# Graph network kernel: keys for five batches at once, one weighted one-hot operation, 116 batches and 61 chunks, and odd units' one-hots on ScalarE

### Which function is being tuned?

```python
h = jnp.maximum(_layernorm(x), 0.0)
h0 = h @ W + b
x = x + segment_sum(edge_weight[:, None] * h0[src], dst, 12500)
h = jnp.maximum(_layernorm(x), 0.0)
sums = segment_sum(edge_attr, src, 12500)
counts = segment_sum(ones, src, 12500)
v_e = sums / maximum(counts, 1.0)[:, None]
out = batchnorm(relu(concat([h, v_e, global_attr[batch]]) @ W1 + b1))
out = batchnorm(relu(out @ W2 + b2))
out = batchnorm(relu(out @ W3 + b3))
x = x + out
```

### What was edited?

- Keys and their transposes are made for five batches (90 tiles) at once; the weights are split into their three parts before the transpose, and the parts stay in PSUM (`aT_ps[:, 2:5]`).
- The three `wlo` operations of a tile become one `scalar_tensor_tensor` over 128 x 384, with the factors read from PSUM.
- 116 batches and 61 chunks (before 99 and 79). The loop has 115 batches with exactly five rank steps each; two of the five stand among the batch's tiles, three among its row products. Fifty rank steps, before 25, stand ahead of the loop. No batches follow it.
- 492 pairs (before 500), nine per chunk in a loop of 54 chunks, six chunks behind it; six load buffers and six one-hot buffers. ScalarE makes the one-hots of odd pairs as relu(1 - |i - x|), in eight activations of 128 columns and one of 1,024.

```diff
-CA = 79
+CA = 61
-BI = 4
-NI = CS // UB - 1
+BI = 5
+NI = CS // UB - 2
+TB = BI * TA
-NP = 500
-LR = 4
-NL = 31
-PPC = (NP - LR) // (2 * NL)
+NL = 27
+LR = 6
+PPC = 9
+NP = 2 * NL * PPC + LR
+PR = 6
...
-        cuts = [2 * KS + (NR - 2 * KS) * i // NG for i in range(NG + 1)]
+        cuts = [2 * KS + (2 * NR - 2 * KS) * i // NG for i in range(NG + 1)]
...
-            with act.Fori(0, CA // 2) as i:
-                weigh(2 * i, 0, i + 1)
-                weigh(2 * i + 1, 1, i + 1)
-            weigh(CA - 1, 0, CA // 2 + 1)
+            def odd_pair(p, j, rounds):
+
+                q = j % LR
+                act.wait_ge(s_ld[q], 16 * rounds)
+                nc.scalar.activation(nprel[:, j // 2 % 2, :], ld[:, q, :, D], ACT.Identity, bias=bases2[:, ds(p, 1)], scale=-1.0)
+                nc.scalar.drain()
+                act.wait_ge(s_pa, p)
+                for t in range(UT):
+                    nc.scalar.activation(poh[:, j % PR, t * P:(t + 1) * P], iota_f[:, :], ACT.Abs,
+                                         bias=nprel[:, j // 2 % 2, t:t + 1])
+                nc.scalar.drain()
+                nc.scalar.activation(poh[:, j % PR, :], poh[:, j % PR, :], ACT.Relu, bias=ones[:, 0:1],
+                                     scale=-1.0).then_inc(s_oha, 1)
+
+            act.wait_ge(s_pt, 1)
+            weigh(0, 0, 1)
+            with act.Fori(0, NL) as i:
+                for j in range(0, 2 * PPC, 2):
+                    odd_pair(2 * PPC * i + j + 1, j + 1, 2 * PPC // LR * i + (j + 1) // LR + 1)
+                    if j == PPC - 1:
+                        weigh(2 * i + 1, 1, i + 1)
+                weigh(2 * i + 2, 0, i + 2)
...
-            def tiles(b, before=None):
+            def tiles(b, j, before=None, late=None):
 
                 for k in range(TA):
+                    if late is not None and k in (5, 11):
+                        late(KS * j + KS - (2 if k == 5 else 1))
+                    t = j * TA + k
                     dve.wait_ge(s_ap, 2 * (TA * b + k) + 2)
-                    V.tensor_scalar(khot[:, k % 2, :], iota_k[:, :], acol[:, k:k + 1], None, ALU.is_equal)
-                    for n in range(3):
-                        last = V.tensor_scalar(wlo[:, k % 2, n, :], iota_b[:, :], acol[:, TA + k:TA + k + 1],
-                                               aw_f[:, n, k:k + 1], ALU.is_equal, ALU.mult)
-                    last.then_inc(s_kh, 1)
+                    V.tensor_scalar(khot[:, k % 2, :], iota_k[:, :], acol[:, t:t + 1], None, ALU.is_equal)
+                    V.scalar_tensor_tensor(out=wlo[:, k % 2, :, :], in0=iota_b[:, :].unsqueeze(1).broadcast_to([P, 3, P]),
+                                           scalar=acol[:, TB + t:TB + t + 1], in1=aT_ps[:, 2:5, t:t + 1].broadcast_to([P, 3, P]),
+                                           op0=ALU.is_equal, op1=ALU.mult).then_inc(s_kh, 1)
...
             with dve.Fori(0, NI) as i:
-                k = NR * i + NR
+                k = NR * i + 2 * NR
                 for j in range(BI):
                     b = BI * i + j + 1
-                    keys(b, (j + 1) % 2, 2 * i + (j + 1) // 2 + 1)
-                    for n in range(steps[j], steps[j + 1]):
-                        rank(k + n, n, n // KS, freed=16 * T * i + 16 * T)
-                        if n == steps[j]:
-                            columns(b)
-                    tiles(b, b - 1)
+                    if j == 2:
+                        keys(i + 2, TB)
+                    def ranks(n):
+                        rank(k + n, n, n // KS, freed=16 * T * i + 32 * T)
+
+                    for n in range(KS * j, KS * j + KS - 2):
+                        ranks(n)
+                        if n == 0:
+                            columns(i + 1, b, BI)
+                    tiles(b, j, b - 1, ranks)
...
-            def tiles(b, before=None):
+            def tiles(b, before=None, late=None):
                 for k in range(TA):
+                    if late is not None and k in (8, 14):
+                        late(KS - (2 if k == 8 else 1))
                     pe.wait_ge(s_kh, TA * b + k + 1)
```

More of the change, by code:

```diff
@@ L64 @@
 assert HU * HV >= B and HT % ST == 0
-assert CS * T == TT and TT * P == E and EG + NB * TA * P == E and RA <= P and NB == BI * NI + 3
-assert UB * (NI + 1) == CS and NP - LR + 1 >= NU + B - 1 and 2 * NL < CA and NP == 2 * NL * PPC + LR
-assert 2 * PPC % LR == 0 and CA % 2 == 1
+assert CS * T == TT and TT * P == E and EG + NB * TA * P == E and RA <= P and NB == BI * NI + 1 and TB <= P
+assert UB * (NI + 2) == CS and UB == BI and NP - LR + 2 >= NU + B - 1 and 2 * NL + 6 < CA
+assert 2 * PPC % LR == 0 and 2 * PPC % PR == 0 and PR % 2 == 0 and CA % 2 == 1 and PPC % 2 == 1
 def gnn_kernel(nc, x, src, dst, ea, ew, w0, b0, gattr, w1, b1, w2, b2, w3, b3, g1, bt1, g2, bt2, g3, bt3, out):
@@ L202, in gnn_kernel @@
         cnt_s = sb("cnt_s", [P, B])
[L204 to L211, removed]
+        arow_i = sb("arow_i", [TB, 3, P], i32)
+        ahl_i = sb("ahl_i", [TB, 2, P], i32)
+        arow = sb("arow", [TB, 5, P])
+        aw_b = sb("aw_b", [TB, P], bf16)
+        abase_i = sb("abase_i", [TB, 1], i32)
+        abase = sb("abase", [TB, 1])
+        abatch = sb("abatch", [TB, BI])
+        batch_of = sb("batch_of", [TB, BI])
+        acol = sb("acol", [P, 2 * TB])
+        pj_i = sb("pj_i", [P, 1], i32)
+        pj_f = sb("pj_f", [P, 2])
+        nprel = sb("nprel", [P, 2, UT])
         khot = sb("khot", [P, 2, KEY], bf16)
@@ L261, in gnn_kernel @@
         MT_all = bank(5, RA)
[L262 to L265, removed]
+        small_ps = PS[:, 3 * 512 + 448:3 * 512 + 464]
+        M_ps = PS[0:RA, 3 * 512 + 128:3 * 512 + 192]
+        aT_ps = bank(6, 5 * TB).rearrange("p (n t) -> p n t", t=TB)
+        ab_ps = PS[0:RA, 6 * 512 + 5 * TB:6 * 512 + 5 * TB + BI]
         aw_ps = bank(3, P, D)
@@ L439, in _ @@
             load_chunk(1, 1)
-            for b in range(2):
-                for n in range(3):
-                    a = tile_v[n][b * TA:(b + 1) * TA, :]
-                    sp.dma_start(arow_i[:, b, n, :], a.bitcast(i32) if n == 2 else a).then_inc(s_al[b], 16)
+            for n in range(3):
+                a = tile_v[n][0:TA, :]
+                sp.dma_start(arow_i[0:TA, n, :], a.bitcast(i32) if n == 2 else a).then_inc(s_al, 16)
             sp.wait_ge(s_vb, 1)
@@ L451, in _ @@
             for i in range(NG):
+                if 0 < i <= UB:
+                    refill(UB + i - 1, i - 1, 1)
                 sp.wait_ge(s_Hs, i + 2)
@@ L462, in _ @@
                         sp.dma_start(bases[:, :], base_d.rearrange("(o c) f -> o (c f)", o=1).broadcast_to([P, 2 * RB])).then_inc(s_bl, 16)
[L464 to L468, removed]
+            load_batches(1, 1, BI)
+            with sp.Fori(0, NI - 1) as i:
+                load_batches(i + 2, BI * i + BI + 1, BI)
                 for j in range(BI):
[L470 to L473, removed]
+                    refill(UB * i + 2 * UB + j, j, i + 2)
+            load_batches(NI + 1, NB - BI, BI)
+            for j in range(BI):
+                refill(UB * NI + UB + j, j, NI + 1)
             sp.wait_ge(s_pt, 1)
             for q in range(UB):
-                sp.wait_ge(s_sc[q], 16 * T * (NI + 1))
+                sp.wait_ge(s_sc[q], 16 * T * (NI + 2))
             def load_unit(p, q):
@@ L573, in gather @@
                         in_offset=bass.IndirectOffsetOnAxis(ap=gsrc_i[:, q, t:t + 1], axis=0)).then_inc(s_g[q], 16)
-            with pool.Fori(0, NI + 1) as i:
+            with pool.Fori(0, NI + 2) as i:
                 for q in range(UB):
                     scatter(UB * i + q, q)
-            pool.wait_ge(s_sc[0], 16 * T * (NI + 1))
-            pool.wait_ge(s_sc[1], 16 * T * (NI + 1))
+            pool.wait_ge(s_sc[0], 16 * T * (NI + 2))
+            pool.wait_ge(s_sc[1], 16 * T * (NI + 2))
             pool.wait_ge(s_Ho[0], 16 * 4)
@@ L628, in _ @@
                 transposed_h(i, hT1[:, 0, :])
+                if 0 < i <= UB:
+                    column(UB + i - 1, i - 1, 2)
             def tile_weights(b, k):
@@ L654, in _ @@
                 for j in range(BI):
-                    column(UB * i + UB + j, j, i + 2)
+                    column(UB * i + 2 * UB + j, j, i + 3)
                     tiles(BI * i + j + 1, BI * i + j)
-                column(UB * i + UB + BI, BI, i + 2)
-            tiles(NB - 2, NB - 3)
-            tiles(NB - 1, NB - 2)
             batch_rows(NB - 1)
@@ L669, in weigh @@
                 last.then_inc(s_mw, 1)
-            with act.Fori(0, CA // 2) as i:
-                weigh(2 * i, 0, i + 1)
-                weigh(2 * i + 1, 1, i + 1)
-            weigh(CA - 1, 0, CA // 2 + 1)
+            def odd_pair(p, j, rounds):
[18 more added lines that the diff above has]
+                weigh(2 * i + 2, 0, i + 2)
+            odd_pair(2 * PPC * NL + 1, 1, 2 * PPC // LR * NL + 1)
+            for c in range(2 * NL + 1, CA):
+                weigh(c, c % 2, c // 2 + 1)
             act.wait_ge(s_b1, 1)
```

(113 more changed lines are left out.)

49 lines of the change are left out of this document (24 added, 25 removed).

### What did one profiled run look like?

One profiled execution on the slowest core, in us unless ns is written; L12 is line 12 of the kernel. 1 busy time (PEld: TensorE's weight loads), 2 busy tenths in 40 slices (PEclk: granted clock), 3 DMA queues, 4 the chain that ended last, 5 costly groups with the idle time before them and its releaser, 6 DMA issues.

```text
span 6609.5 us, 145539 instructions
## 1 busy us (share of the span) xinstructions
PE 5240.7 (79%) x44247; PEld 3627.4 (55%) x44247; DVE 4710.6 (71%) x18918; ACT 2091.3 (32%) x5332; POOL 4326.0 (65%) x4483
## 2 busy tenths in 40 slices
PE   4788888888888888888888888978887877774245
PEld 2455555555555555555555555567777777773232
DVE  7788887888888888888888888866666666663122
ACT  1243443444344444444444444421111111111112
POOL 4667777777777777777777777746666665667720
PEclk6799999999999999999999999989999999996655
DMA  3222222222222222222222222134444444443110
GB/s 89 49 51 52 53 53 52 52 53 53 52 53 52 52 52 53 50 51 52 53 52 53 53 52 53 44 76 100 104 105 102 100 105 106 101 100 69 27 30 20
DMA packets 713328, 417.50 MB, mean 63 GB/s; under 512 B 565105, under 2 KB 576788, under 8 KB 712324
## 3 DMA queue, kind: packets, MB, share of 16 engines
q1 hardware_dynamic: 569783, 261.83, 17.5%
q0 software_dynamic: 142976, 148.29, 8.9%
HBM read 299.14 MB, written 110.61 MB: 62 GB/s over the span
## 4 chain that ended last, share of the span: by engine, by line
PE 56%; DVE 23%; issue 13%; DVEq 3%; ACT 3%; SPq 1%; DMA 1%
PE PS L1324 17%; PE PS L1336 15%; PE PS L1380 8%; DVE wlo L1037 7%; PE PS L1372 7%; DVE S L1101 3%; DVE S L1077 3%; PE PS L1251 3%; PE PS L1252 3%; ACT VT L633 2%; PE PS L1253 2%; DVE khot L1035 1%; DVEq L716 1%; DVE O L790 1%; DVE VT L1109 1%
## 5 line engine op out<-in xcount | busy, mean ns | idle before, releaser
L562 POOL DMA_INDIRECT sorted_d<-S,sidx x3125 | 3042.8, 974 | 1241.1 <-issue 1039.4
L1324 PE MATMUL PS<-khot,wlo 128*128 128x343 bf16 x10692 | 1788.4, 311 | 304.6 <-DVE wlo L1037 175.4
L633 ACT COPY VT<-PS 128x343 f32<-128x343 f32 x3564 | 1621.2, 475 | 560.6 <-PE PS L1324 531.2
L571 POOL DMA_INDIRECT S<-h_tab,gsrc_i x1343 | 1278.6, 952 | 771.2 <-issue 389.2
L1324 PEld LDWEIGHTS PS<-khot,wlo 128*128 128x128 bf16 x10692 | 916.2, 97 | 1123.4 <-ACT VT L633 552.4
L1037 DVE TENSOR_SCALAR wlo<-iota_b,acol,aw_f 128x128 bf16<-128x128 bf16 x5346 | 1420.2, 326 | 0.0
L1336 PE MATMUL PS<-VT,Hs 128*64 128x126 f32 x19404 | 1231.9, 279 | 112.4 <-issue 69.6
L1336 PEld LDWEIGHTS PS<-VT,Hs 128*64 128x64 f32 x19404 | 1060.7, 139 | 398.2 <-issue 328.3
L1380 PE MATMUL PS<-S 128*65 128x128 f32 x7952 | 961.7, 275 | 82.4 <-DVE S L1101 71.2
L1035 DVE TENSOR_SCALAR khot<-iota_k,acol 128x686 bf16<-128x686 f16 x1782 | 796.6, 447 | 298.3 <-PE PS L1324 291.7
L1380 PEld LDWEIGHTS PS<-S 128*65 128x65 f32 x7952 | 857.1, 138 | 182.7 <-DVE S L1101 172.1
(11 more groups left out here) (271 smaller groups left out, 2517.6 us busy)
## 6 DMA issues: line engine op xcount, KB each, us to landing
S<-sorted_d SPq DMA_DIRECT2D x500, 260.0 KB
S<-in_edge_attr SPq DMA_DIRECT2D x125, 800.0 KB
sorted_d<-S,sidx POOLq DMA_INDIRECT x3125
S<-h_tab,gsrc_i POOLq DMA_INDIRECT x1343
h_tab<-Hs SPq DMA_DIRECT2D x7, 448.0 KB
Hs<-rec_d SPq DMA_DIRECT2D x2, 1568.0 KB, 10.3
out<-VT SPq DMA_DIRECT2D x6, 448.0 KB, 3.5
src_c<-in_src SPq DMA_DIRECT2D x125, 12.5 KB
```

Of the source, the lines that this page charges most:

```text
L562: pool.indirect_dma_start(out=sorted_d, out_offset=bass.IndirectOffsetOnAxis(ap=sidx[:, q, t:t + 1], axis=0), in_=es[:, q, t, :], in_offse ...
L571: pool.indirect_dma_start(out=gat[:, q, t * D:(t + 1) * D], out_offset=None, in_=h_tab, in_offset=bass.IndirectOffsetOnAxis(ap=gsrc_i[:, q ...
L633: nc.scalar.copy(A_out[:, h * (B // 2):(h + 1) * (B // 2), k * SPAN:(k + 1) * SPAN], A_ps[(2 * k + h) % 3].rearrange("p (h d) -> p h d", d ...
L1324: last = mm(A_ps[(2 * k + h) % 3], wlo[:, k % 2, n, :], khot[:, k % 2, h * KH:(h + 1) * KH], start=(n == 0), stop=(n == 2))
```

### How long did it take before?

| what | value |
|---|---|
| median of 3 runs | 6,621.52 us (6,621.22 to 6,630.58) |
| profiled execution, its own time | 6,611.34 us |
| its span | 6,609.5 us |
| mean granted TensorE clock | 0.921 |
| busy: TensorE, VectorE, ScalarE, GpSimd | 5,240.7, 4,710.6, 2,091.3, 4,326.0 us |
| first stage's loop, 2,000 to 3,000 us: TensorE, VectorE, ScalarE, GpSimd busy | 872, 812, 402, 725 us, clock 0.98 |
| second stage, 5,000 to 5,500 us: the same | 395, 320, 79, 304 us, clock 0.93 |
| one rank step on TensorE, in the chain of waits | 0.31 + 0.31 + 0.21 us |
| three `wlo` operations, in the chain | 0.76 us |
| 14 row products (28 instructions), in the chain | 1.66 us |

### What was expected?

Three engines nearly fill the main loop: VectorE sets the tiles, TensorE the row products, GpSimd stays just below. Plus 218, 50 and 15, minus 162 and 223 us, sum to minus 102: 6,525 us, range 6,410 to 6,670.

### What happened to the run time?

The edit cost 5.8% of the run time.

The changed kernel takes 7,005.49 us, the median of nine runs. Eight took 6,999.60 to 7,024.74 us; the ninth took 8,400.67 us at a granted clock of 0.63 and is left out of the ratio. The ratio to the kernel before is 1.0581, interval 1.057 to 1.0593: 5.8% slower. The profiled execution took 7,012.14 us, its span is 7,010.3 us.

What follows compares the result with a forecast made beforehand.

Steps and rivals of the forecast that it cites:

- The step that failed: First-stage tiles: single operation takes 5 us off VectorE, two rank steps of 2 us return it; stretch near 22 us.
- The batch forecast: First-stage loop: 115 batches of 37.4 us against 96 of 41.8 and two of about 35, plus 218 us.
- The way to slower that I named: First-stage tiles: operation reading PSUM costs as much as the three; batch 39.5 us, kernel 6,760 us; chance of slower 0.21.
- The tile stretch is VectorE's: First-stage tile stretch, some 22 us: set by VectorE's 8.0 us of key and 14.5 us of weighted one-hots a batch.
- the 25 rank steps moved ahead of the loop: Start of the first stage: 25 more rank steps before the loop add 50 us.
- The chunks without pairs: Last part of the kernel: ten chunks fewer, paced by gathers at 1.32 us each, give minus 223 us.
- the later last scatter: Between first and second stage: the last scatter comes later and adds 15 us.
- The second stage's chunks with pairs: Second stage: 54 chunks of nine pairs at 27.2 us instead of 62 at 26.3 give minus 162 us.
- one-hots from ScalarE: Second stage: they remove only TensorE's wait before each pair, so a chunk of nine pairs takes 27.2 us.

### Why was the prediction wrong?

Forecast were 6,525 us, range 6,410 to 6,670, with a chance of 0.21 for slower; measured were 7,005.5 us, 5.8% slower than the kernel before.

**The main cause of the slowdown is the place of two of the five rank steps, among the tiles.** With all five back among the row products and nothing else undone, the kernel took 6,542.8 us instead of 7,005.5: 463 us less, and 1.3% less than the kernel before. Two rank steps put among the tiles of the kernel before, alone, made it 264 us slower.

**The step that failed** said: the single weighted operation takes 5 us of a batch off VectorE, two rank steps of 2 us put it back, so the tile stretch (the part of a batch in which TensorE makes its 18 tiles) stays near 22 us. It took 27.4 us in the stretch looked at (28.0 to the first row product; 26.4 and 24.9 in two later ones). The batch forecast was 37.4 us; as the change stands it took 41.2. With all five steps among the row products it took 37.3 us, but that is another kernel than the one forecast (a tile stretch of 20.1 us and not 22), so the agreement is luck. The difference of 3.84 us between the two kernels (41.15 less 37.31), 115 times, makes 442 of the 480 us by which the kernel missed the forecast. Three things were wrong in that step:

1. I added VectorE's work as if it ran without a break. With two buffers it may be only two tiles ahead, and cannot put by what it saves on each tile for the rank step to come. TensorE runs out: it idled 2.00 and 1.95 us in one batch. From 1,000 to 4,000 us its idle time before tile products was 4.8 us a batch, against 1.4 us with the steps among the row products. VectorE was busy only 20.0 of those 27.4 us; in most of the rest it waited for TensorE. With a third buffer, and the steps still among the tiles, the kernel took 6,462.1 us, and the idle times in one batch were 1.06 and 1.00 us.
2. I left out the clock. Behind the two idle times of that batch TensorE's granted clock was 0.64 and 0.61 (a mean of its levels 2.4 and 1.2 GHz) for 4.8 and 4.4 us; the lost share is 1.7 us each. Other batches had two such falls, one or none: six of ten idle times between 1,000 and 1,200 us brought one. Over 1,000 to 4,000 us the clock was 0.95, with the steps among the row products 0.99: I estimate from these 0.04 of 41.2 us, 1.6 us a batch on average. The Trainium skill, page "TensorE: Matmul & The Clock Gate", Part 1, section "What's actually happening", says that the gate follows how busy the array has lately been. The trace agrees as far as the falls came right behind idle times of about 2 us and none behind those of 1.0 to 1.3 us; which of the longer ones bring a fall is not shown. How much the clock would cost without the idle time was not tried apart.
3. Its sizes were a little low: a rank step among the tiles put the next tile's one-hots off by 2.4 us, not 2 (3.26 us from one tile to the next, against 0.88); the single operation took 604 ns, not 500, against the 0.81 us of the three. The Trainium skill, page "VectorE: DVE Perf Modes", section "Why PSUM operands drop a tier", says that an operand in PSUM keeps an operation from VectorE's fastest modes. No run here made the same operation with its factor in SBUF, so none shows what the operand in PSUM cost.

**The way to slower that I named** was half right: it was a batch of 39.5 us with two rank steps among its tiles, because the single operation would cost as much as the three. Its reason was wrong. The single operation was not as costly as the three: putting the three back made the kernel 111 us slower (ratio 1.0743 against 1.0581), and with the rank steps among the row products it made it 4.0% slower (1.0269 against 0.9868).

**"The tile stretch is VectorE's" does not hold either.** It was paced by the round trip of two buffers: VectorE may not start on a tile before TensorE has finished the one two before. In the kernel before VectorE was busy 19.4 us of one tile stretch's 22.5, not all of it; the forecast's 22.5 us (8.0 and 14.5) had added up operations that overlap. Without rank steps among the tiles, two tiles took 2.52 us with three operations, 2.14 us with one, and 1.79 us with one and a third buffer, though VectorE's work was then the same. That last kernel took 6,186.9 us, 6.4% less than the kernel before. A third buffer with three operations was not tried, so for the kernel before this rests on the waits on both sides. The 22 us that I had read from the trace happened to fit my sum of VectorE's work, so the sum looked like the reason.

**What was right:** the 25 rank steps moved ahead of the loop cost 59 us (forecast 50). The chunks without pairs took 217 us less (forecast 223). TensorE's gap between the stages grew from 17.3 to 36.1 us, by 19 us (forecast 15, for the later last scatter). The second stage's chunks with pairs took 139 us less (forecast 162), 27.7 us a chunk (forecast 27.2).

**That last size was near in part by luck.** The forecast had one-hots from ScalarE remove TensorE's wait before a pair. It did not go: it grew from 0.17 to 0.25 us a pair, all of it for the even pairs' one-hots, which VectorE still makes. What shrank was the wait before a window, from 3.8 to 3.1 us.

### What carries over to other kernels?

Before a block of work goes between the steps of a producer and a consumer, compare its duration with the producer's lead in buffers, not with the slack of its busy time: 2.4 us of work against a lead of two tiles stopped TensorE for about 2 us, twice a batch, and behind six of ten such stops its clock fell. Where two engines each wait for the other and neither is full, look to the buffers between them: a third one took 5.0% of the kernel before's time off here even without a rank step among the tiles. An idle time of TensorE is to be priced with what its clock may lose behind it, here 1.7 us a fall.

### What did the runs show of the hardware?

- In the changed kernel six of ten idle times of 1.64 to 2.25 us were followed by a fall of TensorE's granted clock, to 0.61 to 0.66 over 4.4 to 4.9 us; behind those of 1.0 to 1.3 us in the kernel with a third buffer the tiles kept their speed. In the kernel before with two rank steps put among its tiles one tile ran at full speed behind 1.80 us and another took 1.89 us instead of 1.05, so the fall does not hang on the idle time alone.
- At the turn of the first stage's loop TensorE idled 3.20 us in the kernel before and 3.55 us in the changed one, and the profile shows nothing that it waited for.
- In the kernel with all rank steps among the row products and a third buffer GpSimd waited for no position between 1,000 and 2,000 us: it made 760 scatters, one in 1.32 us with its issue. For the 25 of a batch I estimate from this 32.9 us, of the 34.1 us that the batch took; so GpSimd would be near to setting the pace. Between 3,000 and 4,000 us it waited 34.8 us for positions.
- On ScalarE a one-hot step of 128 columns took 388 ns and the relu over 1,024 columns 1,148 ns; since they overlap, the eight and the one kept ScalarE busy 3.6 us for a unit (291.1 us for 81), against 1.23 us for VectorE's one operation.
